# Softmax sums of two steps on four 32-column tiles, and the normalisation split over two engines and two blocks

## The edit

In the first query block the sums stay as they were. In the other three, the sums of an even and the following odd key tile are formed together, behind the odd step's products with V: four matmuls, each 32 columns of ones, at column positions 0 and 32 (even step, two heads) and 64 and 96 (odd step). At the end of a head pair VectorE transposes the sums, and ScalarE copies the numerators from p_o to sQ. The next head pair waits for these two. The even and odd sums are added and inverted after the second exponential's table multiplication (NR), and the second transpose and the multiplication, now within sQ, come two steps later (NX). The plan keeps output projections out of the first slots of the first block a little longer.

```diff
 ROUND = np.float32(1536.0)
 
 
-NORMED = (2, 4, 4, 4)
+NORMED = (4, 4, 4, 4)
 
 STEPS = [(qc, d, kt) for qc in range(NQC) for d in range(NP) for kt in range(4 * qc + 4)]
 STEP_NO = {s: i for i, s in enumerate(STEPS)}
...
         if item == ("C1", 7):
             put_out(("T1", 0, 1))
             put_out(("T1", 1, 1))
+    later = {}
     order += [("QK", 0), ("QK", 1)]
     for s in range(0, len(STEPS), 2):
 
...
         order += [("EX", s), ("EM", s)]
         if kt == 0 and s:
             order.append(("NM", s - 1))
+            later[s] = ("NR", s - 1)
+            later[s + 2] = ("NX", s - 1)
         order += [("EX", s + 1), ("EM", s + 1)]
+        if s in later:
+            order.append(later[s])
         order += blocks + loads
         blocks.clear()
         loads.clear()
...
     order += blocks + loads
     loads.clear()
     end = len(STEPS) - 1
-    order.append(("NM", end))
+    order += [("NM", end), ("NR", end), ("NX", end)]
     for item in AFTER:
         order.append(item)
         if item[0] == "OE":
...
         cAr = place("cAr", [128, D], BF16, at_rows)
         sturn = place("sturn", [128, NT, 32], F32, at_rows + 2048)
         sinv, _ = sb("sinv", [128, NT], F32)
+        sodd, _ = sb("sodd", [128, NT], F32)
+        sden, _ = sb("sden", [128, NT], F32)
         sall, _ = sb("sall", [128, 512], F32)
         ones64, _ = sb("ones64", [128, 64], BF16)
+        ones32 = ones64[:, 0:32]
         eye, _ = sb("eye_s", [128, 128], BF16)
         eyeh, _ = sb("eyeh_s", [128, 128], F16)
         sbqc, _ = sb("sbqc", [128, 8], F32)
...
             sem(n) for n in ("v_set", "a_sil", "a_tau", "v_m1", "v_ht", "v_k", "v_q", "a_v"))
         a_k, a_qs = sem("a_k"), sem("a_qs")
         v_bn1, v_st1, g_r1, a_z1, a_ht = (sem(n) for n in ("v_bn1", "v_st1", "g_r1", "a_z1", "a_ht"))
-        a_p, v_p, v_turn, v_rec, v_nrm = (sem(n) for n in ("a_p", "v_p", "v_turn", "v_rec", "v_nrm"))
+        a_p, v_p, a_num, v_turn, v_rec, v_all, v_odd, v_nrm = (
+            sem(n) for n in ("a_p", "v_p", "a_num", "v_turn", "v_rec", "v_all", "v_odd", "v_nrm"))
         v_mg, v_gat, v_wo, v_un, v_wf, v_bo, v_ca, v_cb = (
             sem(n) for n in ("v_mg", "v_gat", "v_wo", "v_un", "v_wf", "v_bo", "v_ca", "v_cb"))
         v_o, v_bn2, v_st2, g_r2, a_z2, v_b = (
...
                 e.wait_ge(a_v, NTH[("V", kt, d // 4)])
                 if s == 0:
                     e.wait_ge(v_set, 1)
-                def products():
-                    for hb in (0, 1):
-                        o = 64 * hb
-                        e.matmul(p_o[o:o + 64, qoff:512], sV[:, kt, 2 * d + hb, :], sP[:, s % 4, hb, qoff:512],
+                if kt == 0 and s:
+                    e.wait_ge(a_num, PAIRS_BEFORE[s])
+                    e.wait_ge(v_turn, PAIRS_BEFORE[s])
+                for hb in (0, 1):
+                    o = 64 * hb
+                    m = e.matmul(p_o[o:o + 64, qoff:512], sV[:, kt, 2 * d + hb, :], sP[:, s % 4, hb, qoff:512],
                                  start=(kt == 0), stop=(kt == 4 * qc + 3), tile_position=(0, o))
-
-                def sums():
+                if qc == 0:
                     for hb in (0, 1):
                         o = 64 * hb
                         m = e.matmul(p_o[o:o + 64, 512 + qoff:1024], ones64[:], sP[:, s % 4, hb, qoff:512],
                                      start=(kt == 0), stop=(kt == 4 * qc + 3), tile_position=(0, o))
-                    return m
-
-                if kt == 0 and s:
-                    e.wait_ge(v_nrm, PAIRS_BEFORE[s])
-                products()
-                sums().then_inc(t_pv, 1)
+                    m.then_inc(t_pv, 1)
+                elif kt % 2 == 1:
+
+                    for i in (kt - 1, kt):
+                        at = max(0, 128 * i - 512 * qc)
+                        for hb in (0, 1):
+                            o = 64 * (i % 2) + 32 * hb
+                            m = e.matmul(p_o[o:o + 32, 512 + at:1024], ones32[:], sP[:, (s - kt + i) % 4, hb, at:512],
+                                         start=(i < 2), stop=(i >= 4 * qc + 2), tile_position=(0, o))
+                        m.then_inc(t_pv, 1)
 
             def projected(t, half, first, end):
 
...
                 e.tensor_mul(sP[:, s % 4, :, lo:lo + width], sP[:, s % 4, :, lo:lo + width],
                              sE[:, 2 * d:2 * d + 2, skip:skip + width]).then_inc(v_p, 1)
 
+            def turn_sums(s):
+                e.wait_ge(t_pv, s + 1)
+                e.transpose(sturn[:].rearrange("p a b -> p (a b)"), p_o[:, 512:1024]).then_inc(v_turn, 1)
+
+            def invert(s):
+
+                qc = STEPS[s][0]
+                n = PAIRS_BEFORE[s]
+                e.wait_ge(v_turn, n + 1)
+                if qc == 0:
+                    e.reciprocal(sinv[:], sturn[:, :, 0]).then_inc(v_rec, 1)
+                    return
+                k = 5 * (n - NP)
+                e.tensor_copy(sodd[0:64, :], sturn[64:128, :, 0]).then_inc(v_odd, 1)
+                e.wait_ge(v_odd, k + 1)
+                for o in (0, 32, 64, 96):
+                    a = 32 * (o // 64)
+                    e.tensor_add(sden[o:o + 32, :], sturn[a:a + 32, :, 0], sodd[a:a + 32, :]).then_inc(v_odd, 1)
+                e.wait_ge(v_odd, k + 5)
+                e.reciprocal(sinv[:], sden[:]).then_inc(v_rec, 1)
+
             def normalise(s):
 
                 qc, d, _ = STEPS[s]
                 n = PAIRS_BEFORE[s]
-                e.wait_ge(t_pv, s + 1)
-                e.transpose(sturn[:].rearrange("p a b -> p (a b)"), p_o[:, 512:1024]).then_inc(v_turn, 1)
-                e.wait_ge(v_turn, 2 * n + 1)
-                e.reciprocal(sinv[:], sturn[:, :, 0]).then_inc(v_rec, 1)
                 e.wait_ge(v_rec, n + 1)
-                e.transpose(sall[:], sinv[:].unsqueeze(2).to_broadcast([128, NT, 32])).then_inc(v_turn, 1)
-                e.wait_ge(v_turn, 2 * n + 2)
-                e.tensor_mul(sQ[qc % 2][:, d, :], p_o[:, 0:512], sall[:]).then_inc(v_nrm, 1)
+                e.transpose(sall[:], sinv[:].unsqueeze(2).to_broadcast([128, NT, 32])).then_inc(v_all, 1)
+                e.wait_ge(v_all, n + 1)
+                e.wait_ge(a_num, n + 1)
+                e.tensor_mul(sQ[qc % 2][:, d, :], sQ[qc % 2][:, d, :], sall[:]).then_inc(v_nrm, 1)
 
             def out_projected(t, half):
                 cols = slice(512 * half, 512 * (half + 1))
...
                 elif item[0] == "EM":
                     near(item[1])
                 elif item[0] == "NM":
+                    turn_sums(item[1])
+                elif item[0] == "NR":
+                    invert(item[1])
+                elif item[0] == "NX":
                     normalise(item[1])
                 elif item[0] == "PK":
                     unpack(item[1])
...
                              p_s[s % 2][:].rearrange("p (h j) -> p h j", h=2)[:, :, qoff:512],
                              AF.Exp, bias=EXPB, scale=F1).then_inc(a_p, 1)
 
+            def numerators(s):
+                qc, d, _ = STEPS[s]
+                e.wait_ge(t_pv, s + 1)
+                e.activation(sQ[qc % 2][:, d, :], p_o[:, 0:512], AF.Identity, bias=F0, scale=F1).then_inc(a_num, 1)
+
             def rows1(t):
                 e.wait_ge(g_r1, 3 * t + 3)
                 if t >= 2:
...
                     out_first_rows(item[1])
                 elif item[0] == "QZ" and item[1] // 4 != 2:
                     integers(item[1])
+                elif item[0] == "NM":
+                    numerators(item[1])
                 elif item[0] == "Z1":
                     rows1(item[1])
                 elif item[0] == "Z2":
```

## What the kernel has to compute

```python
sim = jnp.einsum('bhid,bhjd->bhij', q, k)
sim = sim + jnp.transpose(bias, (2, 0, 1)) * SCALE
causal = jnp.where(i[None, :] > i[:, None], -jnp.inf, 0.0).astype(sim.dtype)
attn = jax.nn.softmax(sim + causal, axis=-1)
out = jnp.einsum('bhij,bhjd->bhid', attn, v)
...
return out @ Wo.T + bo
```

## Baseline

| | us |
|---|---|
| time, median of 3 | 718.35 (718.18 to 719.92) |
| the profiled execution, its own time | 717.04 |
| its span, slowest core | 715.5 |
| TensorE busy | 608.0 (85%) |
| ScalarE busy | 389.6 (54%) |
| VectorE busy | 355.6 (50%) |
| products with V, L695 | 116.8 |
| products with ones, L701 | 111.6 |
| scores, L677 | 92.9 |
| exponentials, L1098 | 268.5 |
| one exponential of 128x1024, mean | 1.021 |
| one copy of 128x512 values out of PSUM on ScalarE (L1144), mean | 0.599 |
| VectorE's chain at the end of a head pair: L958, L960, L962, L964, mean of each | 0.711, 0.254, 0.711, 0.692 |
| mean granted TensorE clock, slowest core | 0.962 |

### Its profile

One profiled execution on the slowest core, in us unless ns is written; L12 is line 12 of the kernel. 1 busy time (PEld: TensorE's weight loads), 2 busy tenths in 40 slices (PEclk: granted clock), 3 DMA queues, 4 the chain that ended last, 5 costly groups with the idle time before them and its releaser, 6 DMA issues.

```text
span 715.5 us, 12487 instructions; the slowest of 8 cores (706.8 to 715.5 us)
## 1 busy us (share of the span) xinstructions
PE 608.0 (85%) x3665; PEld 245.9 (34%) x3665; DVE 355.6 (50%) x683; ACT 389.6 (54%) x484; POOL 103.1 (14%) x215
## 2 busy tenths in 40 slices
PE   1768879799899887899889969979999898997956
PEld 0443334344344333233333323333333233332422
DVE  3212345343276896564622467463233654543685
ACT  2133554446366545457767646555777577776141
POOL 6341112222231011011100010000000000000110
PEclk9999999899999998899999999999999899999997
DMA  7999965735687313136310120422320010201102
GB/s 218 329 227 206 249 213 147 207 119 207 156 248 245 70 19 89 38 111 89 90 60 1 16 31 31 109 83 52 67 31 1 1 60 1 89 2 59 60 31 88
DMA packets 23309, 74.24 MB, mean 104 GB/s; under 512 B 3520, under 2 KB 3552, under 8 KB 21840
## 3 DMA queue, kind: packets, MB, share of 16 engines
q0 software_dynamic: 16240, 51.87, 29.6%
q1 hardware_dynamic: 7008, 21.58, 8.8%
HBM read 78.16 MB, written 9.96 MB: 123 GB/s over the span
## 4 chain that ended last, share of the span: by engine, by line
PE 55%; DVE 15%; issue 10%; DMA 9%; ACT 7%; POOL 2%; DVEq 1%; ACTq 0%; POOLq 0%; SPq 0%
PE p_f L616 12%; PE p_o L695 8%; PE p_s L677 7%; PE p_f L630 6%; PE p_o L701 6%; DMA wo_s<-wqk 5%; PE p_f L753 5%; ACT sP L1098 4%; PE p_f L724 4%; DMA dtau<-staub 3%; DVE x L971 2%; DVE sall L962 2%; DVE sturn L958 2%; PE p_f L645 1%; DVE sam L992 1%
## 5 line engine op out<-in xcount | busy, mean ns | idle before, releaser
L1098 ACT ACTIVATE sP<-p_s 128x1024 bf16<-128x1024 f32 (+1 forms) x320 | 268.5, 893 | 126.4 <-PE p_s L677 125.1
L950 DVE TENSOR_TENSOR sP<-sP,sE 128x480 bf16<-128x480 bf16 (+2 forms) x152 | 51.9, 360 | 175.3 <-ACT sP L1098 175.1
L695 PE MATMUL p_o<-sP,sV 128*64 128x512 bf16 (+3 forms) x640 | 116.8, 364 | 19.2 <-DVE sQ L964 13.4
L701 PE MATMUL p_o<-sP,ones 128*64 128x512 bf16 (+3 forms) x640 | 111.6, 353 | 0.0
L677 PE MATMUL p_s<-sQ,sK 64*128 64x512 bf16 (+3 forms) x640 | 92.9, 357 | 8.3 <-ACT sP L1098 6.5
L616 PE MATMUL p_f<-hT,wqk_s 128*128 128x512 bf16 x368 | 93.7, 390 | 6.1 <-DVE x L971 2.2
L695 PEld LDWEIGHTS p_o<-sP,sV 128*64 128x64 bf16 x640 | 37.7, 109 | 87.7 <-issue 75.5
L630 PE MATMUL p_f<-wv_s,hT 128*128 128x512 bf16 x240 | 59.8, 392 | 6.3 <-DVE clm L879 2.9
L753 PE MATMUL p_f<-wf_s,qT 128*128 128x512 bf16 x208 | 54.8, 393 | 9.1 <-DVE x L971 4.6
L724 PE MATMUL p_f<-wo_s,sQ 128*128 128x512 bf16 x213 | 56.5, 387 | 0.0
L1211 POOL DMA_DIRECT2D wqk_s<-wqk x40 | 22.1, 553 | 217.8 <-PE p_f L616 187.6
(11 more groups left out here) (135 smaller groups left out, 661.4 us busy)
## 6 DMA issues: line engine op xcount, KB each, us to landing
wmb<-wmb POOLq DMA_DIRECT2D x32, 512.0 KB, 6.7
wqk_s<-wqk POOLq DMA_DIRECT2D x40, 256.0 KB, 4.1
wma<-wma POOLq DMA_DIRECT2D x8, 1024.0 KB, 21.2
x<-x SPq DMA_DIRECT2D x15, 512.0 KB, 3.6
out<-x SPq DMA_DIRECT2D x15, 512.0 KB, 2.6
sx<-x POOLq DMA_DIRECT2D x10, 512.0 KB, 10.0
sx_first<-x POOLq DMA_DIRECT2D x6, 512.0 KB, 30.8
wst<-wo SPq DMA_DIRECT2D x6, 512.0 KB, 5.9
```

The lines of the kernel that those rows point to most:

```text
L695: e.matmul(p_o[o:o + 64, qoff:512], sV[:, kt, 2 * d + hb, :], sP[:, s % 4, hb, qoff:512], start=(kt == 0), stop=(kt == 4 * qc + 3), tile_p ...
L701: m = e.matmul(p_o[o:o + 64, 512 + qoff:1024], ones64[:], sP[:, s % 4, hb, qoff:512], start=(kt == 0), stop=(kt == 4 * qc + 3), tile_posit ...
L950: e.tensor_mul(sP[:, s % 4, :, lo:lo + width], sP[:, s % 4, :, lo:lo + width], sE[:, 2 * d:2 * d + 2, skip:skip + width]).then_inc(v_p, 1)
L1098: e.activation(sP[:, s % 4, :, qoff:512], p_s[s % 2][:].rearrange("p (h j) -> p h j", h=2)[:, :, qoff:512], AF.Exp, bias=EXPB, scale=F1).t ...
```

## Measured

The kernel now needs 2.3% less time.

The changed kernel takes 702.37 us (700.06 to 703.12, 4 runs) where the kernel before takes 718.36: a ratio of 0.9767, 95% interval 0.974 to 0.9794, or 16.7 us less.

A forecast was written before the change was run, and what follows sets the result against it. The prediction took TensorE to bound the kernel in the stretch changed. Gains of 15 us (sums) and 9 us (turns), less 3 us for copies and the end, make 21: from 718.35 to about 697 us, range 684 to 714.

The forecast's parts named there:

- Turn of a head pair: Between head pairs, TensorE would wait only for the first transpose and ScalarE's copy, not the whole chain: 9 us back.
- Sums on four tiles: From the second query block on, two steps share four 32-column sums: 25 us of TensorE saved, 15 us realised.
- each full pair of steps saves 0.21 us: From the second query block on, if four tiles run side by side: 96 full pairs, 20 us of TensorE.
- The share that the prediction took as realised, 60%: Part of the 25 us of TensorE time from four-tile sums expected to show in the kernel's time: 15 us.
- Five small operations on VectorE: Added per head pair, off TensorE's path except at the end of the kernel, about 1 us.
- ScalarE's copies: 32 copies, about 19 us of ScalarE; the copies and the kernel's end together were priced at 3 us.
- the late blocks come near ScalarE's pace: With TensorE at 2.2 to 2.4 us per two steps, against 2.04 of exponentials, exponentials begin to end waits.
- The strongest way to a slower kernel: Four-tile sums save nothing; copies delay exponentials at turns, 19 us against 9 gained: about 728 us; chance of slower 0.11.

The follow-up runs named there:

- the split alone: Changed kernel with sums formed again in every step on two tiles of 64 columns, normalisation still split: 695.14 us, ratio 0.9684 to the kernel before.

## Afterwards

### Why the total came out near the forecast and three of its terms did not

The time went down by 16.7 us, and 21 were predicted. The total came out near by luck: large errors of opposite sign cancel. The main cause of the gain is the split of the normalisation, alone worth 22.7 us (695.14 us, ratio 0.9684); everything that belongs to the four-tile sums, which the prediction took for the larger part of the gain, costs 6.0 us on balance.

- **Turn of a head pair, predicted 9 us, measured 22.7.** The prediction said that most of TensorE's 13.4 us of waits for the last step of transpose, reciprocal, transpose, multiply would go. In kind that was right: these waits went entirely, since only a 0.71 us transpose and a 0.60 us copy are left in front of the next products. The term was too small because it counted waits alone. From the second block on, in the profiled executions, TensorE's idle time fell by 12.5 us (63.6 to 51.1) with the split alone, and the time lost by running at 1.2 instead of 2.4 GHz by 9.1 us (15.6 to 6.5). The mean granted clock of all cores rose from 0.957 to 0.978. The lower clock was in the records before the change (0.962 on average on the slowest core) and had no term in the sum.
- **Sums on four tiles, predicted 25 us of TensorE and 15 of time, measured 9 and 5.4.** The streams do run side by side as forecast: four matmuls in 0.40 us. The step that failed is "each full pair of steps saves 0.21 us". Products stay on 64 columns, so TensorE's array changes its tile shape once more in every pair of steps, and that costs about 0.1 us: a pair of steps takes 0.99 us in the changed kernel with only the width of the sums' tiles put back to 64 columns, and 0.89 on four tiles. With products on 32 columns too, that change of shape vanishes, the pair takes 0.76 us and the kernel 695.28. The share that the prediction took as realised, 60%, came out: TensorE's work fell by 8.8 us (443.9 to 435.1) and the time by 5.4.
- **Five small operations on VectorE, predicted "off TensorE's path except at the end of the kernel, about 1 us", measured 10 us.** This is the worst step. Added to the split alone, the copy and four additions, their results unused, brought the ratio from 0.9684 to 0.9824, and from 0.9701 to 0.9842 where the sums were formed late: the same 0.014. TensorE waits for none of their results. But they stand in VectorE's queue 1.15 us long ahead of work that frees TensorE's banks, so where the plan is tight TensorE waits that much longer (at one place 2.13 us became 3.28, on every core). Added to the split alone, they raised TensorE's waits that VectorE ended from 19.2 to 23.9 us, all its idle time from 51.1 to 57.5 and the loss at 1.2 GHz from 6.5 to 13.5, in one profiled execution of each; over all executions that the ratios compare the mean granted clock fell from 0.978 to 0.967.
- **ScalarE's copies, predicted up to 3 us together with the end, measured about 1.** Leaving out their 19.1 us gave a ratio of 0.9753 against 0.9767, within the intervals. That the late blocks come near ScalarE's pace, as the prediction said, shows in TensorE's waits that ScalarE ended: 25.1 us with the sums' tiles put back to 64 columns, 28.8 in the changed kernel, 32.5 with products on 32 columns too. In this last kernel TensorE's work falls by 15.7 us more (435.1 to 419.4) but its idle time rises by 8.4.

Each part is the difference of two kernels in a row of kernels, so the parts add up to the whole by construction and don't confirm each other: 22.7 for the split, -1.2 for late sums (those of two steps formed behind the second step's products), -10.1 for the additions, +5.4 for the four tiles. That the additions cost the same with and without late sums is the one check among them. One line of the diff does nothing, though the change was described otherwise: the first number of NORMED belongs to the first query block, whose plan holds no output projection, and the order of work is the same with 2 as with 4.

The strongest way to a slower kernel, four streams that don't run side by side, is refuted by the trace (0.40 us for four matmuls of 512 columns, 0.39 for one), and so is its other half, copies that delay the exponentials by 19 us (about 1 measured).

### What to carry to other kernels

Time a change on TensorE by the distance from start to start across the whole group, the change of tile shape included, not by the streams alone, and try neighbours on one tile shape (here the ratio went from 0.9767 to 0.9676). An operation that TensorE doesn't wait for isn't free: look at what stands behind it in its engine's queue and whether TensorE waits for that. Where a change has two parts, price each alone, as the sum can hide a part that loses.

### What was not expected of the hardware

- Changing the tile shape costs about 0.1 us each time. In the traces, a matmul of 512 columns follows one of its own shape, with nothing to wait for, after 0.21 to 0.22 us and one of another shape after 0.31: from 64 columns to 128, from 128 to the scores' tiles of 64 rows, from those to 64 columns, from 64 to 32.
- Five VectorE operations of at most 64x16 elements take 0.17 us each, but 1.15 us in the chain: 0.20 from addition to addition, and another 0.10 at each of the two places where one waits for the result of the one before.
- The same wait of TensorE at the same place of the plan was followed by a granted clock below 1.00 on some cores and not on others: over the next 5 us on 7 of 16 cores behind a wait of 2.13 us, and on 38 of 40 behind one of 3.28 to 3.73. Against the split alone, the loss at 1.2 GHz was 5.6 us larger in the changed kernel and 9.1 larger in the kernel before, beside 9.4 and 12.5 us more of idle time.
